# A two-layer graph kernel on one core: how the dense groups are spread over the stages, and how the last stage writes its rows

### Which function is being tuned?

```python
# layer 0
messages = concat([x[src], x[dst]]) @ W_msg + b_msg
agg = segment_sum(messages, dst)
x = layernorm(x + concat([x, agg]) @ W_upd + b_upd)
# layer 1, 4 heads of 32, edges plus one self loop for each node
h = x @ W.T
alpha = leaky_relu(a_src(h)[src] + a_dst(h)[dst])
e = softmax of alpha over the edges of each dst
x = layernorm(x + segment_sum(h[src] * (e + 1), dst))
```

### Which lines change?

Each of the four stages carries one dense group a step. Of the look-ups, 40 move into A, one a step from step 8 on; the rest stay in C. A's second pair of PSUM banks is given to them, so its products use one pair. B multiplies its rows by the whole weight (128 + 8 columns, not 8), and h is copied by ScalarE and stored to DRAM; D loads it and no longer transposes and multiplies. D normalizes in place, into rows, and scatters only partitions 0 to 107 while it runs. The last 20 partitions, whose nodes the last dense groups also write, are stored to DRAM, loaded again as 112 x 35 tiles after all dense stores, and scattered at the end. The copy of a dense group's transposed tiles is VectorE's in D too, as in the other stages.

```diff
-    A_PER, B_PER, C_PER = 2, 1, 1
-    B0 = A_PER * NV
-    C0 = B0 + B_PER * NV
-    assert D == P and T == NV * ST and N == FULL * GROUP + TAIL * J and NG == C0 + C_PER * NV
+    B0, C0, D0 = NV, 2 * NV, 3 * NV
+    assert D == P and T == NV * ST and N == FULL * GROUP + TAIL * J and NG == 4 * NV
     assert T * P - E < T and NV % 4 == 1
     NU = T // 2
-    AHEAD = 8
-    B_LOOK = NV - AHEAD
+    A_LOOK, A_NU = 8, 40
+    EARLY = P - LATE
+    LP = 112
+    LT = LATE * T // LP
+    LS = -(-LT // 4)
+    assert LT * LP == LATE * T and LS <= 9
     EDGES_LAST = E - (P - 1) * T
-    HA = D + H
...
+            def load_d(v):
+
+                atleast(sp, total_made, v - 3)
+                sp.dma_start(ring[:, v % 4, :], step_cols(node_rows, v)).then_inc(node_loaded[v % 4], 16)
+                atleast(sp, parts_made, v - 3)
+                sp.dma_start(h_buf(v), step_cols(h_rows, v)).then_inc(h_loaded[v % 4], 16)
+
+            def store_sums(v):
+
+                sp.wait_ge(summed, v * ST + ST)
+                sp.dma_start(step_cols(src_rows, v), rows[:, v * ST:(v + 1) * ST, :].rearrange("p a d -> p (a d)")
+                             ).then_inc(sums_stored[v % 2], 16)
+
+            def store_late(v):
+
+                sp.wait_ge(fin_made, v + 1)
+                sp.dma_start(step_cols(late_rows, v), rows[EARLY:P, v * ST:(v + 1) * ST, :].rearrange("p a d -> p (a d)")
+                             ).then_inc(late_saved, 16)
+
+            def step_d(v, i, s, g, first):
+                if v > 0:
+                    store_sums(v - 1)
+                dense(g)
+                if v + 3 < NV:
+                    load_d(v + 3)
+                if v >= 3:
+                    store_late(v - 3)
+
+            over_steps(D0, step_d)
+            store_sums(NV - 1)
+            store_out(LAST_GROUP)
+            for v in range(NV - 3, NV):
+                store_late(v)
+
+
+            sp.wait_ge(late_saved, 16 * NV)
             sp.wait_ge(xt_made, NG)
...
+            for k in range(4):
+                sp.wait_ge(out_stored[k], 16 * (NG // 4))
+            late_tiles = late_rows.rearrange("q (t d) -> (q t) d", d=D).rearrange("(p i) d -> p (i d)", i=LT)
+            for k in range(LS):
+                w = min(4, LT - 4 * k) * D
+                sp.dma_start(late_buf(k)[0:LP, 0:w], late_tiles[:, 4 * k * D:4 * k * D + w]).then_inc(late_loaded, 16)
 
 
 
...
+                    t = v * ST + j
+                    pool.indirect_dma_start(out[:, :], bass.IndirectOffsetOnAxis(ap=dst_inner[0:EARLY, t:t + 1], axis=0),
+                                            rows[0:EARLY, t, :], None, bounds_check=N - 1, oob_is_err=False
+                                            ).then_inc(out_scattered, 16)
+
+
+            for k in range(4):
+                pool.wait_ge(out_stored[k], 16 * (NG // 4))
+            pool.wait_ge(late_idx_loaded, 16)
+            for k in range(LS):
+                pool.wait_ge(late_loaded, 16 * LS)
+                for i in range(4 * k, min(4 * k + 4, LT)):
+                    pool.indirect_dma_start(out[:, :], bass.IndirectOffsetOnAxis(ap=late_i[0:LP, i:i + 1], axis=0),
+                                            late_buf(k)[0:LP, (i % 4) * D:(i % 4 + 1) * D], None, bounds_check=N - 1,
+                                            oob_is_err=False).then_inc(late_scattered, 16)
...
-                atleast(pe, ysrc_made, v - 1)
-                atleast(pe, scanned, v * ST - ST)
-                b = 4 + 2 * (s % 2)
+                atleast(pe, ysrc_made, v)
+                atleast(pe, scanned, v * ST)
+                b = 4
...
+            def step_a(v, i, s, g, first):
+                transpose_x(g)
+                if prior(g) is not None:
+                    make_yz(prior(g))
                 a2(v, s)
-                transpose_x(g1)
-                make_yz(d1)
+                look_setup(v)
+                if 0 <= v - A_LOOK < A_NU:
+                    look_up(v - A_LOOK)
...
-                    mm = pe.matmul(bank[:, 4, 2 * H * j:2 * H * (j + 1)], x1_t[:, j * P:(j + 1) * P], w_a[:, :],
-                                   start=True, stop=True)
+                    mm = pe.matmul(bank[:, 4 + j // 2, (j % 2) * HB:(j % 2 + 1) * HB], x1_t[:, j * P:(j + 1) * P],
+                                   w_ha[:, :], start=True, stop=True)
...
-            def d_transpose(v, i, s):
-
-                pe.wait_ge(node_loaded[s % 4], 16 * (i + 1 if s < 4 else i + 2))
-                atleast(pe, d_t_ready, v - 1)
-                transpose4(s % 2, x_in[:, s % 4, :]).then_inc(d_t_made, 1)
-
-            def d_h(v, s):
-
-                pe.wait_ge(d_t_ready, v + 1)
-                atleast(pe, parts_made, v - 1)
-                for j in range(ST):
-                    c = slice(j * P, (j + 1) * P)
-                    mm = pe.matmul(bank[:, 2 + s % 2, c], e_t[:, s % 2, c], w_h[:, :], start=True, stop=True)
-                mm.then_inc(d_h_made, 1)
-
...
+            def step_d(v, i, s, g, first):
+                transpose_x(g)
+                make_yz(prior(g))
+                if first:
+                    pe.wait_ge(soft_dve, SOFT_W)
+                total_x1(v, s)
                 total_terms(v, s)
...
+            def keep_h(v):
+
+                act.wait_ge(e4_made, v + 1)
+                if v == 0:
+                    act.wait_ge(src_saved[1], 16 * (NV // 2))
+                atleast(act, h_stored, 16 * v)
+                nc.scalar.copy(h_st.rearrange("p (b j c) -> p b j c", b=2, j=2),
+                               bank[:, 4:6, 0:2 * HB].rearrange("p b (j c) -> p b j c", c=HB)[:, :, :, 0:D]).then_inc(h_kept, 1)
+
...
+            def finish(v):
                 act.wait_ge(norm_ready, v + 1)
-
-                atleast(act, out_scattered[s % 4], 16 * ST * i)
+                act.wait_ge(sums_stored[v % 2], 16 * (v // 2 + 1))
+                if v < NV - 1:
+                    act.wait_ge(summed, v * ST + ST + 1)
+                else:
+                    act.wait_ge(tail_carried, 1)
                 for j in range(ST):
-                    c = slice(j * D, (j + 1) * D)
-                    last = nc.scalar.activation(out_st[:, s % 4, c], bank[:, 4 + s % 4, c], ACT.Identity,
-                                                bias=shift[:, s % 2, j:j + 1], scale=rstd[:, s % 2, j:j + 1])
+                    last = nc.scalar.activation(rows[:, v * ST + j, :], bank[:, 4 + v % 4, j * D:(j + 1) * D], ACT.Identity,
+                                                bias=shift[:, v % 2, j:j + 1], scale=rstd[:, v % 2, j:j + 1])
...
-            def step_a(v, i, s, gs, first):
-                (g0, d0), (g1, d1) = dense_order(gs)
-                keep_xt(g0)
-                if d0 is not None:
-                    finish_dense(d0)
+            def step_a(v, i, s, g, first):
+                keep_xt(g)
+                if prior(g) is not None:
+                    finish_dense(prior(g))
                 dve.wait_ge(a2_made, v + 1)
                 for j in range(ST):
                     scan_tile(v, s, j)
-                keep_xt(g1)
-                finish_dense(d1)
+                make_keys(v)
+                u = v - A_LOOK
+                if 0 <= u + 1 < A_NU:
+                    reached(u + 1)
+                if 0 <= u - 1 < A_NU:
+                    find(u - 1)
+                    if u % 4 == 0:
+                        name_rows(u // 4 - 1)
 
...
+            def step_d(v, i, s, g, first):
+                if v in (1, 2):
+                    finish(v - 1)
+                elif v > 3:
+                    finish(v - 2)
+                dense_stats(prior(g))
+                if v < 2:
+                    root(v, v)
+                elif v > 2:
+                    root(v - 1, v - 1)
 
...
+            def step_d(v, i, s, g, first):
+                done = prior(g)
+                keep_xt(g)
                 edge_sum(v, 0)
...
                 edge_sum(v, 3)
+                finish_half(done, 0)
                 moments_of(v - 1, s + 3)
+                finish_half(done, 1)
                 if not is_end(v):
                     weight(v + 1)
```

More of the change, by code:

```diff
@@ L38 @@
 NO_ROW = 1e6
+LATE = 20
 SOFT_BACK1 = 2
@@ L175, in build @@
         self_term = delta
[L176 to L179, removed]
+        h_st = delta[:, 1, :]
+        first_x1, first_h, first_sum, first_out = [y_e[:, 1, k * D:(k + 1) * D] for k in range(4)]
+        first_self = x1_t[:, 0:D]
         scratch = out_st[:, :, :].rearrange("p k (j d) -> p (k j) d", d=D)
@@ L244, in atleast, with over_steps @@
                 eng.wait_ge(s, value)
-        def over_steps(eng, g0, per, step, between=None):
+        def over_steps(g0, step):
             for v in range(NV):
-                gs = [(g, g // 4, g % 4) for g in range(g0 + per * v, g0 + per * v + per)]
-                step(v, v // 4, v % 4, gs, v == 0)
+                g = g0 + v
+                step(v, v // 4, v % 4, (g, g // 4, g % 4), v == 0)
         def is_end(v):
```

(233 more changed lines are left out.)

228 lines of the change are left out of this document (94 added, 134 removed).

### What did one profiled run look like?

How to read it: one execution, slowest core, us unless ns; L and a number is a source line. 1 busy time by engine, 2 the same in 40 slices (tenths; PEclk the granted TensorE clock), 3 DMA queues, 4 the chain that set the end, 5 groups by cost and what they waited for, 6 DMA issues and landing times.

```text
span 1467.7 us, 27203 instructions
## 1 busy us (share of the span) xinstructions
PE 1218.4 (83%) x7351; PEld 956.3 (65%) x7351; DVE 1044.7 (71%) x4068; ACT 821.4 (56%) x3390; POOL 769.8 (52%) x806
## 2 busy tenths in 40 slices
PE   3999999999998999999977688888788269988870
PEld 2888888888887778887766566666667145544430
DVE  5556666666667777777766588888888778877771
ACT  0666666666656666666644366666667224444441
POOL 6444545444444555555530356666566027777775
PEclk9999999999999999999988699999999689999995
DMA  3566666666665555555543455665554024444430
GB/s 88 174 190 199 192 196 194 194 198 191 195 189 158 180 180 183 186 185 186 183 140 98 134 149 180 179 174 174 168 175 154 28 82 156 155 142 140 142 127 33
DMA packets 140004, 233.81 MB, mean 159 GB/s; under 512 B 26276, under 2 KB 42709, under 8 KB 139852
## 3 DMA queue, kind: packets, MB, share of 16 engines
q1 hardware_dynamic: 114668, 193.13, 40.3%
q0 software_dynamic: 25184, 38.94, 10.1%
HBM read 129.06 MB, written 115.59 MB: 167 GB/s over the span
## 4 chain that ended last, share of the span: by engine, by line
PE 33%; DVE 25%; DMA 19%; issue 9%; ACT 8%; POOL 4%; SPq 2%; DVEq 0%; POOLq 0%; ACTq 0%
PE bank L611 13%; DMA heads_all<-src_cols 7%; DMA node<-src_cols 6%; DVE out_st L1147 4%; POOL out L548 4%; ACT squares_e L859 4%; PE bank L608 4%; DVE delta L1256 4%; PE bank L596 3%; DVE delta L1245 3%; DMA out<-out_st,dst_inner 3%; PE bank L638 3%; PE bank L637 3%; ACT out_st L982 2%; DVE y_e L1264 2%
## 5 line engine op out<-in xcount | busy, mean ns | idle before, releaser
L611 PE MATMUL bank<-w_yz,x_t 128*128 128x256 f32 x1568 | 411.6, 386 | 0.0
L859 ACT ACTIVATE squares<-bank 128x256 bf16<-128x256 f32 (+1 forms) x784 | 292.3, 378 | 192.9 <-PE bank L611 192.7
L611 PEld LDWEIGHTS bank<-w_yz,x_t 128*128 128x128 f32 x1568 | 303.7, 194 | 56.6 <-issue 1.9
L483 POOL DMA_INDIRECT ring<-in_x,src_i x196 | 185.8, 948 | 205.6 <-PE bank L617 153.8
L524 POOL DMA_INDIRECT ring<-y_rows,src_i x196 | 195.6, 998 | 173.1 <-DMA ring<-src_rows 64.9
L483 POOL DMA_INDIRECT ring<-in_x,heads_all x196 | 186.2, 950 | 187.0 <-PE bank L617 142.0
L548 POOL DMA_INDIRECT out<-out_st,dst_inner x196 | 196.5, 1003 | 111.7 <-ACT out_st L982 60.6
L1147 DVE TENSOR_TENSOR out_st<-bank,s_z 128x256 f32<-128x256 f32 x392 | 166.2, 424 | 13.6 <-DVE s_z L1142 0.2
L608 PE MATMUL bank<-bias_yz,ones_b 128*128 128x512 bf16 x392 | 151.7, 387 | 16.6 <-DVE out_st L1147 11.1
L1142 DVE RECIPROCAL s_z<-root_z 128x2 f32<-128x2 f32 x392 | 62.9, 160 | 142.7 <-ACT root_z L874 142.6
L859 ACT ACTIVATION_READ_ACCUMULATOR squares<-bank 128x1 f32 (+1 forms) x784 | 155.9, 199 | 0.0
(11 more groups left out here) (284 smaller groups left out, 2545.5 us busy)
## 6 DMA issues: line engine op xcount, KB each, us to landing
x_in<-in_x SPq DMA_DIRECT2D x195, 256.0 KB, 3.8
out<-out_st SPq DMA_DIRECT2D x195, 256.0 KB, 2.5
src_rows<-delta SPq DMA_DIRECT2D x49, 256.0 KB, 2.8
y_rows<-y_e SPq DMA_DIRECT2D x49, 256.0 KB, 2.5
node_rows<-node SPq DMA_DIRECT2D x49, 256.0 KB, 3.1
ring<-src_rows SPq DMA_DIRECT2D x49, 256.0 KB, 4.2
x_in<-node_rows SPq DMA_DIRECT2D x49, 256.0 KB, 3.0
src_rows<-rows SPq DMA_DIRECT2D x49, 256.0 KB, 2.0
```

What stands on the lines that cost most here:

```text
L483: pool.indirect_dma_start(dest, None, table, bass.IndirectOffsetOnAxis(ap=idx[:, t:t + 1], axis=0)).then_inc(landed, 16)
L611: mm = pe.matmul(bank[0:parts, b, j * 256:j * 256 + 256], x_t[:, k % 2, r:r + parts], w_yz[:, :], start=False, stop=True, skip_group_check ...
L859: return nc.scalar.activation(squares_to, in_, ACT.Square, scale=float(D) ** -0.5, accum_out=out1)
```

### What were the times without the change?

| | |
|---|---|
| median of three runs | 1471.81 us (1471.41 to 1477.83) |
| the profiled execution | 1469.38 us, span 1467.7 us |
| TensorE matmul busy | 1218.4 us, 83% of the span |
| VectorE busy | 1044.7 us, 71% |
| ScalarE busy | 821.4 us, 56% |
| GpSimd busy | 769.8 us, 52% |
| chain that ended last | PE 33%, DVE 25%, DMA 19%, issue 9%, ACT 8%, POOL 4% |

### What happened to the run time?

| | before | after |
|---|---|---|
| median | 1471.36 us | 1388.79 us (1385.9 to 1391.23) |
| the profiled execution's span | 1467.7 us | 1383.5 us |
| TensorE busy | 1218.4 us | 1147.3 us (83%) |
| VectorE busy | 1044.7 us | 1035.3 us (75%) |
| GpSimd busy | 769.8 us | 808.7 us (58%) |

A forecast was written before the change was run, and what follows sets the result against it. It took TensorE to bind the first stage and GpSimd the last, where VectorE would bind after the change. Terms -90 - 10 - 17 + 65 + 27 gave about -25 us, so 1445 us, in 1408 to 1482.

The forecast's parts named there:

- stage A: First stage, TensorE-bound: one dense group fewer and a look-up more, steps 8.1 to about 6.1 us, counted 90 us shorter.
- stage B: Second stage: end steps with look-ups lose about 20 us, against a wider product for h; counted as a gain of 10.
- stage C: Third stage: twenty steps lose both look-ups, 17 us less.
- steps of D: Last stage: an added dense group makes VectorE bind, 6.3 us a step with waits, 65 us more over 49 steps.
- late scatter and end: After the last stage: 35 late scatters at about 1.28 us, plus store and reload, add 28 to 30 us; summed as 27.
- eight steps of B with look-ups: End of second stage: steps near 10 us at granted clock 0.84; those eight lose about 20 us.
- wide product for h: Second stage: costs 0.4 us of TensorE where it is already 91% busy, cutting the counted gain to 10.
- The way to the other side: Last stage: dense group stalls the engines' single order, steps 7.2 us not 6.3, time 1490 us; chance of slower 0.18.

### Why was the prediction wrong?

The prediction was 1445 us, in 1408 to 1482, with 0.70 for faster; measured were 1388.8. The side was right and the gain of 25 us was a third of the real 83. The main cause of the outcome is the one that it named: a dense group (the work of 512 nodes that needs no edges) costs less in the last stage than in the first. 49 of them left stage A (the sources' rows, TensorE full) and went into stage D (sums, normalization, scatter), where TensorE had room and whose end GpSimd's scatters also held. With the old spread put back alone the changed kernel took 1472.1 us, as the kernel before (1472.9 in the same comparison). There the groups cost 131 us in stage A (first row of B at 442.1 and not 311.1 us) and saved 48 us from D's start to the end (332.3 and not 380.4). The other parts cancel: against the kernel before, that one is 3 us longer in A, 25 and 26 shorter in B and C, and 48 longer from D's start on. What the new spread would bring with the old last stage was not run.

| term | predicted | measured |
|---|---|---|
| stage A | -90 | -128 |
| stage B (first layer's rows of the destinations) | -10 | -22 |
| stage C (look-ups, gather, softmax terms) | -17 | -30 |
| steps of D | +65 | +65 |
| late scatter and end | +27 | +31 |
| sum | -25 | -84 |

**Stage A: the step that failed.** The prediction took a step of A with one dense group fewer and a look-up more to be "about 6.1 us". It was 5.6 with a look-up, 5.5 as a mean, and this term alone missed by 38 of the 59 us. Its own figures, 8.1 less 2.65 for a group and 0.35 more for a look-up, give 5.8: the other 0.3 us a step, 15 us in all, was an allowance for which it named no row, and after the change A has TensorE busy in 180.00 of 180 us. The group was also sized by TensorE's work alone. That work is 2.60 us, but from its start to the next work it took 2.88, since TensorE stood for 0.28 us inside one of the two old groups, and that wait went with the group: 8.11 - 2.88 + 0.35 is 5.58. The look-up's 0.35 us was right, but nine of the 49 steps have none, 3 us. Rounding 95 down to 90 added 5 us.

Beside this, the Trainium skill ("TensorE: Matmul & The Clock Gate", section "Back-to-back issue gap") has an isolated bf16 product of 512 columns take N / 2.4 + 2.5 ns at the full clock, about 216 ns to the next, and about 131 ns in a sustained stream. The trace bears out the first figure and not the second: two such products in a row in A start 0.21 us apart (205.90 and 206.11 us before).

**Stage B: one size wrong, one right by luck.** The eight steps of B with look-ups were priced at 20 us, and two of B's other steps were read into 10 us. From a longer stretch those took 7.25 us (1814 matrix instructions in 280 us, 47 a step), so 48 of them are 348 us, and the 379.4 measured hold 31 us of extra time, which the change takes away. Moving only VectorE's compare to the front of its step brought back 20 us of it: TensorE had waited up to 4.8 us for the one bank, its granted clock was 0.83 as a mean of that stretch, and those steps fell from 11.9 to 8.3 us. The Trainium skill ("PSUM — Partial Sum Buffer", section "Engine vs sequencer instructions") calls VectorE's queue strict FIFO; the trace agrees, as that compare ran last in the step though its products had long been there. The wide product for h was priced at 0.4 us of TensorE a step, 20 us in all, of which the sum counts 10 without saying why. From its start to the next work it takes 1.03 us and not 0.91, so 0.12 more, and B's step with it and the copy and store of h is 0.19 us longer (7.44 against 7.25), 9 us in all. That the 10 came out is luck.

**Stage C: mis-sized.** The loss of look-ups was priced at 17 us, for twenty steps. But 8 of the 40 look-ups came from B: 45 steps of C had look-ups before and 29 after, so sixteen lost them. C, from B's last row to its last product, got 30 us shorter; putting 32 of the look-ups back alone made it 28 us longer. A step without look-ups took 4.9 us (481 matrix instructions of 26 a step in 90 us), where 17 us for twenty steps imply 5.5, and the steps with them fell from 6.4 to 6.1 us, which the prediction had no term for. Why the latter became shorter is open: GpSimd then waits for no names in the stretch that was looked at, and VectorE's waits for its loads last 0.60 and not 0.86 us each, and no run separates the two.

**D and the end: right in the sum.** The prediction had VectorE bind D "at 5.9 and more, with waits 6.3 us", and 307.3 us for 48.5 steps are 6.3. That VectorE's order is what binds was tested too: with one 0.68 us copy a step moved to ScalarE, D took 287.4 us, 20 less. The make-up of the 6.3 is in part luck: VectorE was busy 251.8 of 290 us, 5.5 us a step and not 5.9, and idle for 0.8 and not 0.4. The late scatter is 35 instructions 1.25 us apart, and the end got 31 us longer, where the text had 28 to 30 and the sum 27. What the prediction missed here doesn't show in its sum: normalized in place, D without dense groups runs at 4.2 us a step but then leaves 77 us of scatters behind (last sum 1338.8, last scatter 1416.1, with the old spread put back alone). So a dense group in D fills time that GpSimd needs anyway.

The way to the other side that was named, 7.2 us a step in D through waits among the three engines, didn't come about: VectorE had one wait of 0.6 us a step there, for ScalarE's root (28.7 us in 290).

### What carries over to other kernels?

Price work that leaves a full engine at that engine's whole time, taken from its start to the start of what follows it (here 2.88 us and not 2.60), and don't keep back an allowance for waits that no row shows. Work may be moved to a stage even where it makes each of its steps longer, if another engine has a queue there that sets the end: here 49 groups cost 131 us in one place and 48 in the other, with the rest of the change in place. And where an engine takes a shared buffer back at the end of its step, look at who stands still for it: moving one compare to the front of the step was worth 20 us with no work changed.

### What did the runs show of the hardware?

An indirect DMA of 128-float rows holds GpSimd for nearly the same time whatever the number of rows: 0.94 us for 112 partitions, 0.99 for 108 as for 128 (982 ns before, 989 after), with 0.30 us between two of them, so 1.25 to 1.29 us each. By that, fewer and fuller scatters would save time where GpSimd binds, which no run tried; leaving rows out of each, as D does with 20 of 128 partitions, saved none.
